# MoE expert weights: one packed transfer per group of four experts, and five buffers instead of four

### Which function is being tuned?

```python
logits = x @ gate_w.T
scores = jax.nn.softmax(logits, axis=-1)
topk_w, topk_i = jax.lax.top_k(scores, K)
...
buf = jnp.zeros((E, CAP + 1, H), x.dtype).at[flat_i, slot].set(x[token_ids])
g = jnp.einsum('ech,ehi->eci', buf, w_gate)
u = jnp.einsum('ech,ehi->eci', buf, w_up)
y = jnp.einsum('eci,eih->ech', jax.nn.silu(g) * u, w_down)
out_slots = y[flat_i, slot] * (flat_w * valid)[:, None]
return out_slots.reshape(T, K, H).sum(axis=1)
...
shared = jax.nn.silu(hidden_states @ sw_gate) * (hidden_states @ sw_up) @ sw_down
return y + shared
```

### What does the change do?

The weights of a group are packed on the host into 128 rows of 17408 B, `GROUP_ROW` = 4352 words: gate and up, the first 128 rows of each down matrix, and a tail part. The last 48 rows of a down matrix (the tail) share a block by pairs: experts 0 and 2 lie on partitions 0 to 47, experts 1 and 3 on partitions 64 to 111. One transfer brings a group, into one of five buffers. `hh` has 128 + 112 columns: the tail of the hidden values is written twice, once for either position, each time multiplied by a mask that is one for the slots of even or of odd experts, so that the product over 112 rows takes up only the right expert. Some small tiles lie in other places. In the first layer groups 0 to 3 are loaded ahead of the end of the routing.

```diff
-INNER_SPLIT = (96, 80)
+MAIN = 128
+TAIL = INNER - MAIN
+ODD_TAIL = 64
+TAIL_ROWS = ODD_TAIL + TAIL
+GROUP_ROW = EPG * CHUNKS * SHARED + EPG * DIM + EPG // 2 * DIM
-WBUFS = 4
+WBUFS = 5
...
-            e.dma_start(gu_w[b], a["expert_in"][g]).then_inc(s_w[b], 16)
-            for k, rows in enumerate(INNER_SPLIT):
-                e.dma_start(dn_w[b][0:rows, k], a[f"expert_out{k}"][g]).then_inc(s_w[b], 16)
+            e.dma_start(group_w[b], a["expert_rows"][g]).then_inc(s_w[b], 16)
...
             e.dma_start(table[TOKENS:TOKENS + 1], zrow).then_inc(s["rows"], 16)
+            if first:
+                load_group(e, 3)
...
-            for g in range(3 if first else WBUFS, GROUPS):
+            for g in range(4 if first else WBUFS, GROUPS):
                 load_group(e, g)
...
-                for k, rows in enumerate(INNER_SPLIT):
-                    lo = k * INNER_SPLIT[0]
-                    ins = nc.tensor.transpose(bank[1][0:rows, k * P:(k + 1) * P], hh[g % 2][:, lo:lo + rows], ident[:])
+                for k, rows in enumerate((MAIN, TAIL_ROWS)):
+                    ins = nc.tensor.transpose(bank[1][0:rows, k * P:(k + 1) * P], hh[g % 2][:, k * MAIN:k * MAIN + rows], ident[:])
...
-                for k, rows in enumerate(INNER_SPLIT):
+                for k, rows in enumerate((MAIN, TAIL_ROWS)):
                     for j in range(EPG):
+                        w = dn_tail[g % WBUFS][0:rows, j // 2, :] if k else dn_w[g % WBUFS][:, j, :]
                         ins = nc.tensor.matmul(bank[6][CAP * j:CAP * (j + 1), 0:DIM],
-                                               hT[g % 2][0:rows, k, CAP * j:CAP * (j + 1)],
-                                               dn_w[g % WBUFS][0:rows, k, j, :], start=(k == 0), stop=(k == 1))
+                                               hT[g % 2][0:rows, k, CAP * j:CAP * (j + 1)], w, start=(k == 0), stop=(k == 1))
...
-                    nc.vector.tensor_tensor(hh[g % 2], sg[g % 2], bank[2 + g % 2][:, INNER:SHARED], ALU.mult
-                                            ).then_inc(s["h"], 1)
+                    nc.vector.tensor_tensor(hh[g % 2][:, 0:MAIN], sg[g % 2][:, 0:MAIN], bank[2 + g % 2][:, INNER:INNER + MAIN], ALU.mult)
+                    for odd in range(2):
+                        lo = MAIN + ODD_TAIL * odd
+                        ins = nc.vector.scalar_tensor_tensor(out=hh[g % 2][:, lo:lo + TAIL], in0=sg[g % 2][:, MAIN:INNER],
+                                                             scalar=parity[:, odd:odd + 1], in1=bank[2 + g % 2][:, INNER + MAIN:SHARED],
+                                                             op0=ALU.mult, op1=ALU.mult)
+                    ins.then_inc(s["h"], 1)
```

More of the change, by code:

```diff
@@ L285, in moe @@
         s, base = shared_sems("moe", dict(
-            w=7 * 16, wsh=64, rows=32, halfin=16, tokrow=32, logit=4, shmm=12, mt=2, tokt=1, xgt=GROUPS, gu=GROUPS, ht=GROUPS,
+            w=8 * 16, wsh=64, rows=32, halfin=16, tokrow=32, logit=4, shmm=12, mt=2, tokt=1, xgt=GROUPS, gu=GROUPS, ht=GROUPS,
             y=GROUPS, lgsb=5, exp=1, shg=12, shu=12, bufT=GROUPS, sg=GROUPS, hTsb=GROUPS, expin=1,
@@ L289, in moe @@
             xrow=16, sdm=8, sdx=8, seen=1, seent=1, pairs=1, **{f"gat{i}": 16 * (hi - lo) for i, (lo, hi) in enumerate(GATHERS)},
-            **{f"wb{b}": 48 * GROUPS // WBUFS for b in range(WBUFS)}))
+            **{f"wb{b}": 16 * len(range(b, GROUPS, WBUFS)) for b in range(WBUFS)}))
         sl = sems(tag, "oneh mix done")
@@ L300, in moe @@
         c = Carve()
-        gu_w = [c(EPG * CHUNKS * SHARED).rearrange("p (e k i) -> p e k i", e=EPG, k=CHUNKS) for _ in range(WBUFS)]
-        dn_w = [c(EPG * 2 * DIM).rearrange("p (k e d) -> p k e d", e=EPG, k=2) for _ in range(WBUFS)]
+        group_w = [c(GROUP_ROW) for _ in range(WBUFS)]
+        main_at = EPG * CHUNKS * SHARED
+        tail_at = main_at + EPG * DIM
+        gu_w = [w[:, 0:main_at].rearrange("p (e k i) -> p e k i", e=EPG, k=CHUNKS) for w in group_w]
+        dn_w = [w[:, main_at:tail_at].rearrange("p (e d) -> p e d", e=EPG) for w in group_w]
+        dn_tail = [w[:, tail_at:GROUP_ROW].rearrange("p (e d) -> p e d", e=EPG // 2) for w in group_w]
         hsT = xn[:].rearrange("p t d -> p (t d)")[:, 0:6 * BLOCK].rearrange("p (b c n) -> p b c n", b=2, c=3)
@@ L314, in moe @@
         yp = c(3 * GROUPS * DIM // 2, BF16).rearrange("p (k g d) -> p k g d", k=3, g=GROUPS)
-        c.at = max(c.at, end)
+        yp_end, c.at = c.at, end
+        gate = c(2 * P).rearrange("p (k e) -> p k e", k=2)
+        v8 = c(TILES * 8).rearrange("p (t e) -> p t e", t=TILES)
+        r8 = c(TILES * 8).rearrange("p (t e) -> p t e", t=TILES)
+        top32 = c(64)
+        best = c(CAP)
+        bestB = c(64)
+        tok = c(CAP)
+        tokrow = c(P, parts=GROUPS)
+        assert c.at <= yp_end
+        c.at = yp_end
         top = c.at
@@ L320, in moe @@
         prob = c(TILES * EXPERTS).rearrange("p (t e) -> p t e", t=TILES)
+        iota_n = c(TOKENS // 2)
+        zrow = c(ROW, parts=1)
         assert c.at <= end
@@ L329, in moe @@
         sg = [c(INNER) for _ in range(2)]
-        hh = [c(INNER) for _ in range(2)]
+        hh = [c(MAIN + TAIL_ROWS) for _ in range(2)]
         hT = [c(DIM).rearrange("p (k n) -> p k n", k=2) for _ in range(2)]
         yres = [c(DIM) for _ in range(2)]
-        gate = c(2 * P).rearrange("p (k e) -> p k e", k=2)
         sh_w = c(CHUNKS * 2 * SHARED).rearrange("p (k g i) -> p k g i", k=CHUNKS, g=2)
         sh_d = c(3 * DIM).rearrange("p (c d) -> p c d", c=3)
-        v8 = c(TILES * 8).rearrange("p (t e) -> p t e", t=TILES)
-        r8 = c(TILES * 8).rearrange("p (t e) -> p t e", t=TILES)
         esum = c(TILES)
         einv = c(TILES)
[L340 to L344, removed]
         tokp = c(GROUPS)
@@ L354, in moe @@
         junk = c(EPG)
-        iota_n = c(TOKENS // 2)
         iota_bf = c(P // 2, BF16)
@@ L359, in moe @@
         jmask = c(EPG)
-        zrow = c(ROW, parts=1)
+        parity = c(2)
         def load_group(e, g):
@@ L380, in sync @@
             for dst, src in ((iota_n, "iota_row"), (iota_bf, "iota_bf"), (tile_off, "tile_off"),
-                             (key_off, "key_off"), (jmask, "slot_mask"), (thresh, "pair_starts")):
+                             (key_off, "key_off"), (jmask, "slot_mask"), (parity, "slot_parity"), (thresh, "pair_starts")):
                 e.dma_start(dst, a[src]).then_inc(s["w"], 16)
@@ L409, in pe @@
             ln_pe(e)
-            e.wait_ge(s["w"], base["w"] + 7 * 16)
+            e.wait_ge(s["w"], base["w"] + 8 * 16)
             e.wait_ge(s["lgsb"], base["lgsb"] + 1)
@@ L483, in gate_up @@
             def gate_up(g):
-                e.wait_ge(s_w[g % WBUFS], base[f"wb{g % WBUFS}"] + 48 * (g // WBUFS + 1))
+                e.wait_ge(s_w[g % WBUFS], base[f"wb{g % WBUFS}"] + 16 * (g // WBUFS + 1))
                 e.wait_ge(s["bufT"], base["bufT"] + g + 1)
@@ L589, in act @@
                         e.wait_ge(s["y"], base["y"] + g - 2)
-                    hi = INNER_SPLIT[0]
-                    nc.scalar.copy(hT[(g - 1) % 2][0:hi], bank[1][0:hi, 0:DIM]
+                    nc.scalar.copy(hT[(g - 1) % 2], bank[1][:, 0:DIM]
                                    .rearrange("p (k n) -> p k n", k=2)).then_inc(s["hTsb"], 1)
@@ L601, in dve @@
             nc.vector.memset(lg[:, :, EXPERTS:66], -BIG)
+            for h in hh:
+                nc.vector.memset(h[:, INNER:MAIN + ODD_TAIL], 0.0)
             nc.vector.memset(zrow, 0.0)
@@ L1796, in constants @@
     c["rope"] = np.stack([np.cos(angle), np.sin(angle)]).astype(f)
+    c["slot_parity"] = (np.arange(P)[:, None] // CAP % 2 == np.arange(2)[None, :]).astype(f)
     c["slot_mask"] = (np.arange(P)[:, None] // CAP == np.arange(EPG)[None, :]).astype(f)
@@ L1806, in host_arrays @@
     gu = np.concatenate([d.pop("L0_ffn_w_gate"), d.pop("L0_ffn_w_up")], axis=-1)
[L1807 to L1811, removed]
+    down = d.pop("L0_ffn_w_down").reshape(GROUPS, EPG, INNER, DIM)
+    rows = np.zeros((GROUPS, P, GROUP_ROW), np.float32)
+    main_at, tail_at = EPG * CHUNKS * SHARED, EPG * CHUNKS * SHARED + EPG * DIM
+    rows[:, :, 0:main_at] = gu.reshape(GROUPS, EPG, CHUNKS, P, SHARED).transpose(0, 3, 1, 2, 4).reshape(GROUPS, P, main_at)
+    rows[:, :, main_at:tail_at] = down[:, :, 0:MAIN].transpose(0, 2, 1, 3).reshape(GROUPS, P, EPG * DIM)
+    for odd in range(2):
+        tail = down[:, odd::2, MAIN:].transpose(0, 2, 1, 3).reshape(GROUPS, TAIL, EPG // 2 * DIM)
+        rows[:, ODD_TAIL * odd:ODD_TAIL * odd + TAIL, tail_at:] = tail
+    d["expert_rows"] = rows
     qkv = d.pop("L0_attn_w_qkv")
```

### What does the profiler show before the change?

One profiled execution on the slowest core, in us unless ns is written; L12 is line 12 of the kernel. 1 busy time (PEld: TensorE's weight loads), 2 busy tenths in 40 slices (PEclk: granted clock), 3 DMA queues, 4 the chain that ended last, 5 costly groups with the idle time before them and its releaser, 6 DMA issues.

```text
span 1547.5 us, 23126 instructions
## 1 busy us (share of the span) xinstructions
PE 1338.1 (86%) x7912; PEld 598.3 (39%) x7912; DVE 1055.9 (68%) x2271; ACT 705.7 (46%) x929; POOL 203.9 (13%) x243
## 2 busy tenths in 40 slices
PE   5975789989868679588999999999999999999977
PEld 3442378654325545262222322222222323223153
DVE  6442462573325768697888978887888888888065
ACT  2211102232110123544666666666666666667932
POOL 0420002015000037431000000000000000000012
PEclk9998999989978889698999999999999999999988
DMA  9499617033996002991422443134422443230011
GB/s 308 123 298 250 156 40 230 1 113 117 286 246 197 26 2 82 237 142 57 71 39 50 79 80 48 49 63 79 80 34 48 78 80 50 51 60 1 1 55 55
DMA packets 71450, 157.09 MB, mean 102 GB/s; under 512 B 14655, under 2 KB 51617, under 8 KB 64929
## 3 DMA queue, kind: packets, MB, share of 16 engines
q1 hardware_dynamic: 69802, 150.36, 41.3%
q0 software_dynamic: 1536, 5.24, 1.2%
HBM read 137.52 MB, written 17.84 MB: 100 GB/s over the span
## 4 chain that ended last, share of the span: by engine, by line
PE 64%; DVE 13%; DMA 13%; issue 5%; ACT 2%; POOL 1%; SPq 1%; DVEq 0%; ACTq 0%
PE psum L1396 15%; PE psum L1340 14%; PE psum L1384 13%; DMA area<-in_expert_out 11%; DVE area L1593 4%; PE psum L548 4%; PE psum L432 3%; PE psum L1008 2%; PE psum L826 2%; PE psum L492 1%; DVE xn L202 1%; PE psum L514 1%; PE psum L448 1%; PE psum L418 1%; PE psum L837 1%
## 5 line engine op out<-in xcount | busy, mean ns | idle before, releaser
L1593 DVE TENSOR_REDUCE area<-psum 128x1 f32<-128x512 f32 x1024 | 646.7, 685 | 113.9 <-PE psum L1340 104.5
L1522 ACT ACTIVATE area<-psum 128x1024 f32<-128x1024 f32 x512 | 500.6, 1023 | 242.3 <-PE psum L1384 242.1
L1340 PE MATMUL psum<-area 96*128 96x512 bf16 x1024 | 364.4, 392 | 39.3 <-DVE area L1593 27.3
L1384 PE MATMUL psum<-area 99*128 99x512 bf16 x1024 | 308.3, 384 | 14.5 <-issue 8.2
L1396 PE MATMUL psum<-area 128*32 128x512 f32 x2048 | 272.7, 605 | 1.0 <-ACT area L1522 1.0
L1340 PEld LDWEIGHTS psum<-area 96*128 96x128 bf16 x1024 | 99.4, 98 | 342.8 <-DVE area L1593 247.7
L1384 PEld LDWEIGHTS psum<-area 99*128 99x128 bf16 x1024 | 96.5, 99 | 128.6 <-issue 30.9
L1709 POOL TENSOR_TENSOR area<-area 128x16 f32<-128x16 f32 x16 | 3.6, 224 | 744.1 <-DVE area L1617 744.1
L492 PE MATMUL psum<-area 128*32 128x352 f32 x512 | 52.9, 537 | 53.0 <-DMA area<-in_expert_out 49.2
L585 ACT ACTIVATE area<-psum 128x176 f32<-128x176 f32 x32 | 10.2, 318 | 191.0 <-PE psum L492 191.0
L250 ACT COPY xnT<-psum 128x512 f32<-128x512 f32 x48 | 27.6, 587 | 131.8 <-PE psum L261 131.7
(11 more groups left out here) (227 smaller groups left out, 1375.0 us busy)
## 6 DMA issues: line engine op xcount, KB each, us to landing
area<-in_expert_in SPq DMA_DIRECT2D x32, 1408.0 KB, 15.3
area<-k_parts SPq DMA_DIRECT2D x96, 256.0 KB, 9.6
area<-v_ones SPq DMA_DIRECT2D x16, 1024.0 KB, 14.8
area<-in_expert_out SPq DMA_DIRECT2D x32, 384.0 KB, 16.8
area<-in_expert_out SPq DMA_DIRECT2D x32, 320.0 KB, 20.2
area<-q_parts SPq DMA_DIRECT2D x96, 64.0 KB, 2.3
dispatch_table<-xn SPq DMA_DIRECT2D x2, 2048.0 KB, 8.6
area<-in_L_ffn_switch_w SPq DMA_DIRECT2D x16, 256.0 KB, 4.3
```

Source lines behind the costliest of these rows:

```text
L1340: nc.tensor.matmul(bank[5 + (b + j) % 3], QS[b][0:STACK, h, qt * P:(qt + 1) * P], KS[b][0:STACK, h, kc * BLOCK:(kc + 1) * BLOCK], start=Tr ...
L1384: ins = nc.tensor.matmul(bank[h], KS[b][0:STACK_M, h, kt * P:(kt + 1) * P], QS[b][0:STACK_M, h, :], start=True, stop=True)
L1522: nc.scalar.activation(PT[kt % 2][:, 2 * pair:2 * pair + 2, :], psum[:, 2 * pair * 512:(2 * pair + 2) * 512].rearrange("p (h n) -> p h n", ...
L1593: nc.vector.tensor_reduce(mx[:, j // 4, j % 4:j % 4 + 1], bank[5 + (r + j) % 3], AX_X, ALU.max).then_inc(s["mxd"], 1)
```

### How long did it take before?

| | |
|---|---|
| median of three runs | 1543.3 us (1538.21 to 1547.92) |
| profiled execution, time | 1549.87 us |
| profiled execution, span | 1547.5 us |
| mean granted TensorE clock | 0.944 |
| PE / DVE / ACT / POOL busy | 1338.1 / 1055.9 / 705.7 / 203.9 us |
| DMA, whole span | 157.09 MB, 102 GB/s |
| chain that ended last | PE 64%, DVE 13%, DMA 13%, issue 5% |
| of it, waits for `in_expert_out` | 11% |
| loads of `in_expert_in` | 32 of 1408 KB, median 15.3 us from issue to landing |
| loads of `in_expert_out` | 32 of 384 KB, 16.8 us; 32 of 320 KB, 20.2 us |

### Did it help?

The edit saved 3.4% of the run time.

The changed kernel takes 1490.61 us (median of four runs, 1487.81 to 1492.69), against 1543.2 us before: a ratio of 0.9658, 95% interval 0.9623 to 0.9693, so 52.6 us less. The forecast was 1514 us with a range of 1496 to 1529 us: the direction held, the size did not.

The account below looks back on a forecast made before the run. The expert-weight stream was taken to bound each MoE layer; -9 - 5.7 + 3 + 1 gave about -11 us per layer, -15 with a faster rate. Over two layers, -29 us was taken: 1514 us, range 1496 to 1529.

Parts of the forecast that it names:

- What binds: Each MoE layer, where the change acts: bound by the stream of expert weights, not compute; a group takes 9.0 us.
- The shape: Expert-weight loads, each MoE layer: 128-row transfers spread evenly, saving 5.7 us in the tail, little before; perhaps 5% more rate.
- The fifth buffer: Each MoE layer: one more group loaded ahead leaves 11 groups instead of 12 for the saturated stretch, about -9 us.
- The costs: Each MoE layer: padding +3 us, group 3 loaded ahead up to +1 us, two small VectorE operations per group off the path.
- the padded bytes: Expert-weight loads: 2176 KB instead of 2112 KB per group, 3% more, +3 us per layer.
- the earlier load: Group 3 loaded ahead of the small transfers of the routing: up to +1 us.
- The way to the other side: Expert-weight loads: 17 KB rows 15% slower per byte, 10.7 us per group, near 1560 us; slower by over 1%: chance 0.04.

### Why the direction was right and the size was not

**What binds.** The prediction said that each MoE layer is bound by the stream of expert weights and not by compute. That was right. With nothing changed but the weight transfers padded to 128 rows, TensorE's idle time between the first `gate_up` and the mixing of the first MoE layer fell from 34.3 to 11.5 us, and the stretch from 117.2 to 90.9 us. But the prediction read "TensorE waits four times, 19 to 23 us each". Those pieces of the chain run from the issue of a load to its landing, and TensorE worked through most of them: in that stretch its matmuls waited for weights eleven times, 27.0 us together and 6.1 us at most.

**The shape: the step that failed.** The prediction saw that the 80-row transfer lands 6 us behind the 96-row one, took it for some engines lagging in the tail, and gave it 5.7 us per layer, "and little for the stretch before it, where all engines are busy", with at best 5% more rate. This term was far too small: padding alone shortened the stretches of the two layers by 26.3 and 28.2 us. A DMA share of 1.02 was read as engines that work at their limit; but the share counts the time that packets are under way, and the same rows can be under way for longer: a row of 4096 B took 0.284 us before and 0.160 us with padding (median, first MoE layer). At full share the rate of the padded kernel was 414 GB/s between 86 and 110 us and 419 GB/s between 110 and 136 us, where it had been 293 and 255 GB/s: 41% and 64% more, not 5%.

**The main cause of the gain** is that every weight transfer now covers all 128 partitions. The kernel before with its 96-row and 80-row transfers padded by zero rows to 128, and nothing else changed, took 1491.0 us against 1490.6 us of the full change, although it moves 15% more bytes in three transfers per group. The reverse holds too: the changed kernel with each group cut into transfers of 96 and 32 partitions took 1586.3 us, at 219 GB/s, slower than the kernel before; its rows of 17408 B took 1.273 us each instead of 0.648 us. And it is not that short transfers pay for themselves alone: with only the 96-row one padded, the rate was 324 GB/s and the time 1522.7 us, and rows of the full transfer beside took 0.550 us on average instead of 0.434 us with both padded (first MoE layer).

Why this is so lies below what the traces show, since they do not tell which engine wrote which partition, and it stays open. The Trainium skill, "SBUF — State Buffer", section "Door 1: The DMA port swizzle", maps the 128 partitions on 16 ports such that partitions 0 to 63 reach only 8 of them. By that map of the Trainium skill 96 partitions put eight rows on each of eight ports and four on each of the others, and 80 partitions load eight ports and half of four more. The Trainium skill, "DMA: Bandwidth & Descriptors", section "The descriptor swizzle", says that in a transfer to 128 partitions each engine writes one port of its own. The rates with full transfers fit this: 414 to 419 GB/s, near the 435 GB/s that the Trainium skill gives in the section on the port swizzle as the ceiling of the ports.

The map gives the direction of the loss but not its size. If every transfer waited for its fullest port at the 27.2 GB/s of that section of the Trainium skill, an estimate for a group in 96 and 32 partitions is 12 rows of 17408 B in 7.7 us, 290 GB/s, and for the three transfers of the kernel before eight rows each of 11264, 4096 and 4096 B in 5.7 us, 378 GB/s. Measured were 219 and 255 GB/s. So uneven ports alone do not account for the loss; how the rows of a short transfer fall on the engines was not seen in any run.

**The fifth buffer: wrong.** The prediction gave it 9 us per layer, as one group less in the saturated stretch. The changed kernel with four buffers took 1488.8 us, no slower than with five (1490.6 us), and TensorE has no wait for a load of weights in either MoE layer: at 416 GB/s a group of 2176 KB takes 5.4 us, the pace of the stretch itself (86.9 us for 16 groups). The term rested on a stretch that the other part of the change removed. Even where the stream stays slow (groups cut by rows, 219 GB/s) the fifth buffer is not worth the same in both layers: in the first one it cost 4 us, because the load ahead held up the gathers of token rows, and the stretch from `gate_up` to the mixing was no shorter; in the second one that stretch took 126.7 us instead of 139.1 us, as the fifth group comes in during the attention layer. In the medians the fifth buffer saved 11.9 us there, but the intervals of the two kernels overlap.

That the direction came out right is owed to the shape alone. The largest term of the sum, the buffer's 9 us per layer, gave nothing that can be seen, and the term for the shape was too small by some 20 us per layer; the two errors offset each other in part, by luck.

**The costs: right to be small.** The prediction charged 3 us per layer for the padded bytes and 1 us for the earlier load. The padded kernel moves 12% more weight bytes than the packed one; its stretches took 90.9 us each, against 86.9 and 89.5 us, and the medians of the whole are the same (1491.0 and 1490.6 us). The two additional VectorE operations per group are absent from the padded kernel and present in the changed one, whose stretches are the shorter ones, so no cost of theirs can be seen; no run adds them alone. The first `gate_up` came 0.4 us later than before.

**The way to the other side** was that rows of 17 KB move 15% slower per byte. They moved faster per byte than the rows of the kernel before: a row of 17408 B took 0.648 us, and one of 11264 B had taken 0.590 us (medians, first MoE layer). With all transfers full, that row of 11264 B took 0.427 us, the same rate per byte.

**What the sum left out.** With the waits gone, TensorE also ran its matmuls faster. The granted clock was 1.00 instead of 0.92 in the first stretch and 0.99 instead of 0.89 in the second, and the busy time for the same matmuls fell by 5.8 and 10.3 us: 16 of the 60 us that the two stretches gave back. A sum of DMA terms alone doesn't hold this.

### What carries over to other kernels?

Where a stretch waits for its weights, give every weight transfer 128 rows, by packing or, if that is awkward, by zero rows: here 15% more bytes moved at 419 instead of 255 GB/s. When the DMA share is 1.0, compare GB/s with the best full-share window of any kernel at hand before calling it the limit; 255 GB/s at a share of 1.02 was a loss, not a ceiling. Don't read a DMA piece of the chain, which runs from issue to landing, as the engine's wait; the list of waits has that. And do not add the gain of a deeper prefetch to that of a faster stream: once the stream keeps up, the depth was worth nothing here.

### What did the runs show of the hardware that was not expected?

- A short transfer slows the full ones beside it in the queue. Rows of 11264 B of a 128-row transfer took 0.590 us (median, first MoE layer) beside 96-row and 80-row transfers and 0.427 us beside full ones.
- Cutting the same bytes and the same long rows from one transfer of 128 partitions into 96 and 32 doubled the time of a row, from 0.648 to 1.273 us (median); windows of the two kernels at a DMA share of 1.0 moved 416 and 219 GB/s.
- TensorE's granted clock was 0.75 on average in the window of 136 to 163 us of the kernel before, where it was busy for 16 of 27 us, and 1.00 in the changed kernel's window of 110 to 136 us, where it was busy for 24.56 of 26 us. Over both layers the `gate_up` matmuls averaged 537 ns before and 463 ns after, for the same shape.
